# A gather held until the third one before it has landed, and one wait moved to the head of each group of gathers

## The chip, the cores and the metric

The program runs on one core of one Trainium2 chip. The metric is the device time of one execution in microseconds (us). The core has five engines with a queue of instructions each: TensorE (PE; its weight loads are shown apart, as PEld), VectorE (DVE), ScalarE (ACT), GpSimd (POOL) and SyncE (SP). An engine takes its instructions in order; engines wait for each other, and for transfers, on semaphores.

## The reference, cut

One graph layer: a graph attention (gnn), a gated mixing block (mix) and a mixture of eight experts (ffn), added to the input rows. 3125 nodes with 256 features, 50000 edges sorted by target node. The part that the change touches is the attention:

```python
h_prime = (x @ W + b).reshape(n, K, F_OUT)            # K = 8 heads of 32
h_src = jnp.sum(h_prime * a_src, axis=2)
h_trg = jnp.sum(h_prime * a_trg, axis=2)
e = leaky_relu(h_src[src] + h_trg[trg], 0.2)
exp_e = jnp.exp(e - jnp.max(e))
denom = segment_sum(exp_e, trg, n)
msg = h_prime[src] * (exp_e / (denom[trg] + 1e-10))[:, :, None]
out = segment_sum(msg, trg, n)
```

Then x = x + gnn(xn) + mix(xn), and x = x + ffn(layernorm(x)).

## The kernel before

Nodes lie in 25 tiles of 128 rows. The kernel first normalises and projects all nodes and writes each node's projected row, 256 features and 8 source scores, 1056 bytes, to a table in HBM (projected_rows).

The edges lie in 33 groups of 1536 (the last has 848). A group is 12 chunks of 128 edges (the last has 7), so there are 391 chunks. For each chunk GpSimd issues one indirect transfer that gathers 128 table rows, by the source nodes of its edges, into a slot of the buffer G. There are five slots, one group each. In the kernel before, all gathers of a slot count on one semaphore (gath), 16 for each landed gather.

All engines walk the groups in a fixed order that is written out by hand. Around group g:

- VectorE: messages(g) (L1206 one-hot matrix, L1216 maximum, L1218 rows times exponentials), collect(g - 1) (L1224, adds the sums of a group to its node tiles, then frees the slot: g_free), scores(g + 1) (waits until the group's gathers have landed, then L1175 adds up the target scores, L1177 the source scores, L1202 the leaky ReLU), window(g + 2) (L1158 to L1163, the operands of the next target products), and mix(t) for a node tile (L1320 to L1328).
- TensorE: targets(g + 1) (L757, the target scores of each edge, counted on hte_ready), out_features (L821), u_rows (L814, three increments of u_mm per tile), channels (L803), sums(g) (L768, counted on seg_ready), then two data-dependent branches that are rarely taken (more_sums, more_targets) and mixed_out (L828, counted on r_mm).
- ScalarE: exponentials (L489, L493), squares (L504, L506), batch_norm (L521), mixed_out (L527, which waits for r_mm).
- SyncE: one broadcast of a group's target numbers per group (L363, 384 KB), issued when a buffer is free.
- GpSimd: gather(grp) for all 33 groups, one after the other. Every wait there holds back all later gathers.

What sets the order of GpSimd's gathers (L431 to L447):

- Ahead of the first gather of a group: the slot is free (g_free), and the sums of the group three before are done (seg_ready at grp - 2).
- Ahead of the sixth (c == 5): the target products of the group before are done (hte_ready at grp).
- Ahead of the tenth (c == 9): the products u_rows of a node tile are done (u_mm).

The stage of the edge groups runs beside the mixing block, one node tile per group, from some 68 us to some 676 us. The experts follow: 56 steps on TensorE, ScalarE and VectorE, without GpSimd.

Of the kernel before, what the change touches and what calls it, by code (L numbers as in the profile page):

```python
# [45 lines left out]
CHUNKS = [EC] * (NG - 1) + [-(-LASTE // P)]  # L46
TSHIFT = P.bit_length() - 1
PAD_DST = -1000000
SLOTS = 5
# [3 lines left out]
XT = 8  # L53
MIX0 = 2
LEAD = 2
PARTS = 3
XS = 12

# [26 lines left out]
def need(eng, sem, count):  # L85

    if count > 0:
        eng.wait_ge(sem, count)
# [14 lines left out]
def program(nc, a, out):  # L103
    with ExitStack() as ctx:
# [3 lines left out]
        def sem(name):  # L108
            return ctx.enter_context(nc.semaphore(name))
# [148 lines left out]
        s = {}  # L258
# [15 lines left out]
        ):  # L274
            s.update({k: sem(k) for k in names_.split()})
        x_part = [sem(f"x_part{i}") for i in range((NT - 1) // XT)]
        gath = [sem(f"gath{i}") for i in range(SLOTS)]
        dstl = [sem(f"dstl{i}") for i in range(2)]
        x_back = [sem(f"x_back{i}") for i in range(XS)]
        w_raw = [sem(f"w_raw{i}") for i in range(2)]  # L280
# [1 line left out]
        def exps(par, chunks=EC):  # L282

            return b_seg[par][:, EXPS:EXPS + chunks * H].rearrange("p (c h) -> p c h", c=chunks)

        def rounds_of(t):

            if t == -1:
                return (0,), (1, 2)
            first_ = 3 * (t // 2 + 1)  # L290
            both = ((first_,), (first_ + 1,)) if t % 2 == 0 else ((first_ + 2,), ())
            return tuple(tuple(r for r in slot if r < ROUNDS) for slot in both)
# [120 lines left out]
        @block.gpsimd  # L413
        def _(pool):
            g = nc.gpsimd
            chain = Chain(pool, s["gchain"])
            g.memset(x_in[:, NT - 1, 0:F], 0.0).then_inc(s["x_pad"], 1)
            g.memset(src_l[:, NG - 1, :], 0).then_inc(s["edge_fill"], 1)
            g.memset(dst_l[:, NG - 1, :], PAD_DST).then_inc(s["edge_fill"], 1)
            g.memset(ones[:, :], 1.0).then_inc(s["consts"], 1)  # L420
            g.memset(ablk[:, :, :], 0.0).then_inc(s["consts"], 1)
            g.memset(ip[:, 1:MC + 1, :], 0.0).then_inc(s["consts"], 1)
            chain.link(g.memset(ident[:, :], 0.0))
            g.iota(row_i, pattern=[[1, P]], base=0, channel_multiplier=0).then_inc(s["consts"], 1)
            g.iota(col_i[:, :], pattern=[[0, 1]], base=0, channel_multiplier=1).then_inc(s["consts"], 1)
            g.affine_select(out=ident[:, :], in_=ident[:, :], compare_op=ALU.not_equal, fill=1.0, base=0,
                            pattern=[[-1, P]], channel_multiplier=1).then_inc(s["idn"], 1)
            g.memset(avg[:, :], 1.0 / P).then_inc(s["consts"], 1)
            g.memset(x_in[:, :, F:XP], 1.0).then_inc(s["consts"], 1)

            def gather(grp):  # L431
                slot, t = grp % SLOTS, grp - LEAD - MIX0
                need(pool, s["g_free"], grp - SLOTS + 1)
                if grp == 1:
                    pool.wait_ge(s["sw_mm"], 1)
                if grp == 2:
                    pool.wait_ge(s["var_mm"], 1)
                need(pool, s["seg_ready"], grp - LEAD)
                for c in range(CHUNKS[grp]):
                    if c == 5:  # L440
                        need(pool, s["hte_ready"], grp - LEAD + 2)
                    if c == 9 and 0 <= t < NT:
                        pool.wait_ge(s["u_mm"], 3 * t + 3)
                    g.indirect_dma_start(  # L444
                        out=G[slot][:, c, :], out_offset=None, in_=table[:, :],
                        in_offset=bass.IndirectOffsetOnAxis(ap=src_l[:, grp, c:c + 1], axis=0),
                    ).then_inc(gath[slot], 16)  # L447
            pool.wait_ge(s["edges"], 16 * 9)
            pool.wait_ge(s["tout"], 16 * NT)
            for grp in range(NG):  # L450
                gather(grp)

            pool.wait_ge(s["r_mm"], NT)
            g.memset(bo4, 0.0).then_inc(s["bo_clear"], 1)
# [220 lines left out]
        def _(pe):  # L675
# [77 lines left out]
            def per_edge(g):  # L753

                par, w = g % 2, PARTS * H
                for c in range(CHUNKS[g]):
# [226 lines left out]
        def _(dve):  # L983
# [182 lines left out]
            def parts_of(ch):  # L1166
                return b_hte[:, 0:ch * PARTS * H].rearrange("p (c j h) -> p c h j", c=ch, j=PARTS)

            def scores(g):

                ch, par = CHUNKS[g], g % 2
                z = zed[par][:, 0:ch, :]
                dve.wait_ge(gath[g % SLOTS], sum(16 * CHUNKS[i] for i in range(g % SLOTS, g + 1, SLOTS)))
                dve.wait_ge(s["hte_ready"], g + 1)
                V.tensor_reduce(z, parts_of(ch), AX.X, ALU.add).then_inc(s["z_part"], 1)  # L1175
                dve.wait_ge(s["z_part"], g + 1)
# [88 lines left out]
            link(V.memset(mxe[:, :, :], 0.0))  # L1265
            window(1)
            scores(0)


# [38 lines left out]
            link(V.tensor_tensor(tiny[:, 12:18], baff[:, 0, :], baff[:, 1, :], ALU.mult))  # L1308
            V.tensor_tensor(baff[:, 1, :], mixvec[:, 1, :], tiny[:, 12:18], ALU.subtract).then_inc(s["baff_ready"], 1)
            scores(1)  # L1310
            window(2)

# [39 lines left out]
            for g in range(1, NG):  # L1352
# [14 lines left out]
                if g + 1 < NG:  # L1367
                    scores(g + 1)
# [238 lines left out]
```

## Time and profile before

| | |
|---|---|
| median of 3 runs | 1174.09 us (1169.53 to 1175.2) |
| profiled execution | 1171.58 us, span 1169.7 us |
| busy: TensorE | 966.8 us, 83% of the span |
| busy: VectorE | 789.4 us, 67% |
| busy: ScalarE | 508.7 us, 43% |
| busy: GpSimd | 376.8 us, 32%, of it 373.4 us for the 391 gathers of L444 |
| moved by the gathers' queue | 52.88 MB of 89.34 MB |

A row of the timeline gives start, duration, engine, line, operation, output and input and how many instructions were merged; in brackets how long the engine had stood idle before it, and who released it. "remote" stands for a release that the trace can't put down to an engine of this core or to a known queue; "issue" for time in which the engine waited for nothing that the profile shows. Starts are in us from the start of the span. The ends of matmuls are modelled.

### The profile page before, as it was taken

What the parts mean: (1) busy time and instruction counts of PE and PEld (TensorE: products, weight loads), DVE (VectorE), ACT (ScalarE), POOL (GpSimd) and SP (SyncE); (2) the same over time, 40 slices, a digit from 0 to 9 for tenths busy, and PEclk for the clock granted to TensorE, in tenths of its full rate; (3) what the DMA queues carried; (4) which work ended last, traced back from release to release, by engine and by line L of the source; (5) the groups of instructions that cost most, each with busy time, mean ns of one, the idle gap of its engine ahead of it and who ended that gap; (6) DMA issues with size and microseconds to landing.
All of it is one profiled execution on the core that took longest, in us unless ns stands there. A gap on an engine that the chain in (4) does not pass through costs nothing.

```text
span 1169.7 us, 14947 instructions
## 1 busy us (share of the span) xinstructions
PE 966.8 (83%) x5195; PEld 830.1 (71%) x5195; DVE 789.4 (67%) x1394; ACT 508.7 (43%) x1016; POOL 376.8 (32%) x408
## 2 busy tenths in 40 slices
PE   0998488877887878788763458999999999999996
PEld 0776366766676767667652347889978899998986
DVE  6786558778598788688875875676555554554544
ACT  1200033433433433354422135656645666666663
POOL 0034756666666666666667200000000000000000
PEclk9997788889998899889887677999999999999999
DMA  7332434443434434334356310000000000000012
GB/s 209 115 89 72 136 97 113 125 116 107 116 110 124 117 114 112 106 115 126 106 167 184 94 55 1 1 1 1 28 1 1 27 28 1 28 1 1 1 37 74
DMA packets 51372, 89.34 MB, mean 76 GB/s; under 512 B 10455, under 2 KB 34347, under 8 KB 51278
## 3 DMA queue, kind: packets, MB, share of 16 engines
q0 software_dynamic: 18768, 52.88, 16.6%
q1 hardware_dynamic: 32509, 35.27, 9.5%
q8 instruction: 52, 0.85, 0.3%
q14 instruction: 43, 0.34, 0.1%
HBM read 81.42 MB, written 6.68 MB: 75 GB/s over the span
## 4 chain that ended last, share of the span: by engine, by line
PE 50%; DVE 24%; issue 9%; another core or an unknown queue 8%; ACT 6%; DVEq 2%; DMA 1%; SPq 0%; ACTq 0%; POOL 0%; POOLq 0%
PE bank L888 12%; PE bank L889 11%; PE bank L890 11%; DVE G L1218 4%; DVE U L1326 4%; PE bank L814 2%; PE bank L698 2%; PE bank L768 2%; PE bank L727 2%; DVE oh L1206 2%; ACT junk L506 2%; PE bank L803 1%; DVE sums L1224 1%; PE bank L955 1%
## 5 line engine op out<-in xcount | busy, mean ns | idle before, releaser
L444 POOL DMA_INDIRECT G<-projected_rows,src_l x391 | 373.4, 955 | 279.0 <-issue 108.4
L1489 DVE TENSOR_TENSOR hil<-hid,hil 128x1024 fp32r<-128x1024 f32 (+2 forms) x112 | 121.9, 1089 | 201.5 <-ACT hil L639 201.4
L768 PE MATMUL bank<-G,oh 128*128 128x264 f32 x782 | 196.8, 411 | 37.0 <-DVE G L1218 32.1
L631 ACT ACTIVATE hid<-bank,faff 128x512 f32<-128x512 f32 (+2 forms) x224 | 158.9, 722 | 151.3 <-PE bank L890 149.3
L768 PEld LDWEIGHTS bank<-G,oh 128*128 128x128 f32 x782 | 157.7, 204 | 70.4 <-DVE G L1218 35.8
L888 PE MATMUL bank<-ew,hil 128*128 128x256 f32 (+1 forms) x400 | 113.5, 284 | 1.5 <-DVE feat_rows L1501 1.5
L889 PE MATMUL bank<-ew,hil 128*128 128x256 f32 (+1 forms) x400 | 113.2, 283 | 0.0
L890 PE MATMUL bank<-ew,hil 128*128 128x256 f32 (+1 forms) x400 | 113.0, 283 | 0.0
L639 ACT CAST hil<-hid 128x1024 fp32r<-128x1024 f32 (+2 forms) x112 | 105.2, 939 | 9.9 <-ACT hid L631 0.4
L1218 DVE TENSOR_TENSOR G<-G,bank 128x3072 f32<-128x3072 f32 (+1 forms) x33 | 109.1, 3305 | 0.0
L888 PE MATMUL bank<-frh,ew 128*128 128x512 f32 (+2 forms) x224 | 85.7, 383 | 9.9 <-DVE frl L1465 9.8
L803 PE MATMUL bank<-feat_rows,wqkv 128*128 128x256 f32 (+1 forms) x312 | 75.1, 380 | 22.5 <-ACT TT L521 15.9
L1501 DVE SCALAR_TENSOR_TENSOR feat_rows<-bank,gate,feat_rows 128x256 f32<-128x256 f32 (+1 forms) x200 | 83.2, 475 | 5.7 <-PE bank L890 4.5
L889 PE MATMUL bank<-frl,ew 128*128 128x512 f32 (+2 forms) x224 | 84.0, 375 | 0.0
L1326 DVE RECIPROCAL U<-U 128x512 f32<-128x512 f32 x25 | 83.8, 3353 | 0.0
L890 PE MATMUL bank<-frh,ew 128*128 128x512 f32 (+2 forms) x224 | 83.6, 373 | 0.0
L803 PEld LDWEIGHTS bank<-feat_rows,wqkv 128*128 128x128 f32 x312 | 58.6, 194 | 33.1 <-ACT TT L521 17.7
L888 PE MATMUL bank<-hil,ew 128*128 128x512 f32 (+2 forms) x224 | 82.0, 366 | 0.0
L890 PE MATMUL bank<-hil,ew 128*128 128x512 f32 (+2 forms) x224 | 81.8, 365 | 0.0
L889 PE MATMUL bank<-hil,ew 128*128 128x512 f32 (+2 forms) x224 | 81.6, 364 | 0.0
L888 PEld LDWEIGHTS bank<-ew,hil 128*128 128x128 f32 (+1 forms) x400 | 75.6, 189 | 3.1 <-issue 1.9
L889 PEld LDWEIGHTS bank<-ew,hil 128*128 128x128 f32 (+1 forms) x400 | 75.5, 189 | 1.2
(292 smaller groups left out, 1620.4 us busy)
## 6 DMA issues: line engine op xcount, KB each, us to landing
dstb<-targets SPq DMA_DIRECT2D x32, 384.0 KB
G<-projected_rows,src_l POOLq DMA_INDIRECT x391
projected_rows<-sums SPq DMA_DIRECT2D x25, 132.0 KB, 2.8
x_in<-in_x SPq DMA_DIRECT2D x3, 1024.0 KB, 8.5
U<-in_x SPq DMA_DIRECT2D x24, 128.0 KB
out<-feat_rows SPq DMA_DIRECT2D x24, 128.0 KB
TT<-in_W SPq DMA_DIRECT2D x8, 256.0 KB
wqkv<-in_W SPq DMA_DIRECT2D x8, 256.0 KB
```

The lines of the kernel that those rows point to most:

```text
L444: g.indirect_dma_start(out=G[slot][:, c, :], out_offset=None, in_=table[:, :], in_offset=bass.IndirectOffsetOnAxis(ap=src_l[:, grp, c:c + ...
L631: A.activation(hid[layer][:, m, 0:cols], bank[2 * layer + m][:, 0:cols], ACT.Relu, bias=faff[:, 2 * layer + 1, j:j + 1], scale=faff[:, 2 * ...
L639: A.copy(hidh[layer][par][:, :, 0:cols], hid[layer][:, :, 0:cols]).then_inc(hi, 1)
L768: ins = T.matmul(b_seg[g % 2][:, 0:ROW], oh[g % 2][:, c, :], G[g % SLOTS][:, c, :], start=(c == 0), stop=(c == ch - 1))
L803: ins = T.matmul(b_z[:, i * 256:i * 256 + cols], wqkv[:, k, c * P:(c + 1) * P], FM[:, k, start:start + cols], start=(k == 0), stop=(k == K ...
L888: T.matmul(out_, lh, rh, start=(k == 0), stop=False)
L889: T.matmul(out_, lh, rl, start=False, stop=False)
L890: return T.matmul(out_, ll, rh, start=False, stop=(k == KC - 1))
L1218: V.tensor_tensor(m3, m3, exps(par, ch)[:, :, :, None].broadcast_to([P, ch, H, DH]), ALU.mult).then_inc(s["msg_ready"], 1)
L1326: link(V.reciprocal(vbuf[par], vbuf[par]))
L1489: V.tensor_tensor(hidl[layer][par][:, :, 0:cols], hid[layer][:, :, 0:cols], hidh[layer][par][:, :, 0:cols].bitcast(F32), ALU.subtract).the ...
L1501: ins = V.scalar_tensor_tensor(out=m, in0=y.rearrange("p (c n) -> p c n", c=KC), scalar=gate[0:rows, t, e:e + 1], in1=m, op0=ALU.mult, op1 ...
```

## The change

- The five semaphores gath become fifteen, three for each slot. Chunk c of a group counts on number c modulo 3.
- Each gather waits until the gather three before it has landed. For the first three chunks of a group these are the last three of the group before.
- The first gather of a group waits for the target products of the group before (hte_ready at grp), as the sixth did. The wait for seg_ready and that at the sixth gather are gone; those for g_free, at the tenth gather for u_mm, and for groups 1 and 2 stay.
- scores(g) on VectorE waits for three semaphores where it waited for one.

```diff
+WAYS = 3
-        gath = [sem(f"gath{i}") for i in range(SLOTS)]
+        gath = [[sem(f"gath{i}_{j}") for j in range(WAYS)] for i in range(SLOTS)]
+        def landed(grp, way):
+            return 16 * sum(len(range(way, CHUNKS[i], WAYS)) for i in range(grp % SLOTS, grp + 1, SLOTS))
 ...
-                need(pool, s["seg_ready"], grp - LEAD)
+                need(pool, s["hte_ready"], grp)
                 for c in range(CHUNKS[grp]):
-                    if c == 5:
-                        need(pool, s["hte_ready"], grp - LEAD + 2)
                     if c == 9 and 0 <= t < NT:
                         pool.wait_ge(s["u_mm"], 3 * t + 3)
+                    if c < WAYS and grp:
+                        pool.wait_ge(gath[(grp - 1) % SLOTS][c], landed(grp - 1, c))
+                    elif c >= WAYS:
+                        pool.wait_ge(gath[slot][c % WAYS], landed(grp - SLOTS, c % WAYS) + 16 * (c // WAYS))
                     g.indirect_dma_start(
                         out=G[slot][:, c, :], out_offset=None, in_=table[:, :],
                         in_offset=bass.IndirectOffsetOnAxis(ap=src_l[:, grp, c:c + 1], axis=0),
-                    ).then_inc(gath[slot], 16)
+                    ).then_inc(gath[slot][c % WAYS], 16)
 ...
-                dve.wait_ge(gath[g % SLOTS], sum(16 * CHUNKS[i] for i in range(g % SLOTS, g + 1, SLOTS)))
+                for way in range(WAYS):
+                    dve.wait_ge(gath[g % SLOTS][way], landed(g, way))
                 dve.wait_ge(s["hte_ready"], g + 1)
```

## Rows read from the trace of the kernel before

**Rows 1.** The page, part 1: busy us, share of the span, instructions.

```profile
PE 966.8 (83%) x5195; PEld 830.1 (71%) x5195; DVE 789.4 (67%) x1394; ACT 508.7 (43%) x1016; POOL 376.8 (32%) x408
```

**Rows 2.** Busy time by stretch: length, then PE, PEld, DVE, ACT, POOL, clock, DMA share, GB/s.

```profile
169.14:465.77 296.63, 246.53 (x1220) 205.57 (x1218) 238.81 (x308) 119.61 (x323) 192.41 (x202) 0.92 0.41 116
465.77:595.28 129.51, 99.26 (x496) 82.64 (x496) 105.84 (x150) 54.32 (x161) 82.25 (x87) 0.89 0.40 113
329.92:346.16 16.24, 14.09 (x75) 11.54 (x74) 14.02 (x19) 6.68 (x20) 10.34 (x11) 1.00 0.42 117
561.23:578.25 17.02, 12.99 (x66) 10.74 (x66) 14.80 (x21) 7.01 (x23) 10.77 (x12) 0.90 0.39 112
```

**Rows 3.** Waits from 160 to 600 us: waiter, releaser, us, times, longest.

```profile
ACT feat_rows L527 <- remote: 129.3, 20, 14.3
POOL G L444 <- issue: 82.2, 270, 0.3
POOL G L444 <- remote: 36.6, 15, 3.1
...
DVE zed L1175 <- remote: 9.3, 2, 6.7
```

**Rows 4.** Timeline of GpSimd: first and last gather of a group, first of the next.

```profile
239.15 0.95 POOL L444 DMA_INDIRECT G<-projected_rows,src_l  x1 [3.07 <-remote]
...
253.11 0.95 POOL L444 DMA_INDIRECT G<-projected_rows,src_l  x1 [0.30 <-issue]
256.94 0.94 POOL L444 DMA_INDIRECT G<-projected_rows,src_l  x1 [2.87 <-DVEq L1257]
```

**Rows 5.** Timeline of TensorE and ScalarE around the same group change.

```profile
249.17 1.89 PE L828 MATMUL bank<-wres,oT 128*128 128x256 f32 x8
250.90 0.45 PE L757 MATMUL bank<-hsel,ohT 128*128 128x24 bf16 x12
256.31 0.37 ACT L527 COPY feat_rows<-bank 128x256 f32<-128x256 f32 x1 [10.06 <-remote]
...
257.71 5.25 PE L814 MATMUL bank<-ip,TT_odd 128*128 128x256 f32 x12
...
262.99 0.60 ACT L506 ACTIVATE junk<-bank 128x512 bf16<-128x512 f32 x1 [0.45 <-PE bank L814]
```

**Rows 6.** Timeline of the start, 122 to 157 us, groups 2 to 4.

```profile
122.16 1.97 PE L803 MATMUL bank<-feat_rows,wqkv 128*128 128x256 f32 x8
128.73 0.94 POOL L444 DMA_INDIRECT G<-projected_rows,src_l  x1 [0.30 <-issue]
132.00 0.46 DVE L1175 TENSOR_REDUCE zed<-bank 128x96 f32<-128x288 f32 x1 [4.64 <-remote]
143.71 0.94 POOL L444 DMA_INDIRECT G<-projected_rows,src_l  x1 [0.30 <-issue]
148.04 1.02 ACT L521 ACTIVATE TT<-bank,baff 128x256 f32<-128x256 f32 x2 [14.34 <-remote]
149.12 0.49 DVE L1224 SCALAR_TENSOR_TENSOR sums<-bank,above,sums 128x264 f32 x1 [8.82 <-remote]
149.17 0.94 POOL L444 DMA_INDIRECT G<-projected_rows,src_l  x1 [4.53 <-remote]
...
155.84 0.45 PE L757 MATMUL bank<-hsel,ohT 128*128 128x24 bf16 x12
156.56 0.94 POOL L444 DMA_INDIRECT G<-projected_rows,src_l  x1 [1.44 <-PE bank L757]
```

**Rows 7.** Busy time by stretch, without and with a broadcast of target numbers.

```profile
366.00:368.50 2.50, 2.50 (x7) 2.02 (x6) 1.43 (x5) 0.97 (x3) 1.89 (x3) 0.50 0.44 123
368.50:371.00 2.50, 2.50 (x13) 2.13 (x12) 1.45 (x6) 2.09 (x8) 1.89 (x3) 0.99 0.77 247
```

**Rows 8.** Timeline at 344.64 us, and the DMA queues with packets from 342 to 346.

```profile
344.64 0.37 ACT L527 COPY feat_rows<-bank 128x256 f32<-128x256 f32 x1 [4.16 <-remote]
...
q0 software_dynamic: 77, 0.19, 17.0%
```

## The prediction

> **What bounds the kernel now.** I read the page's busy shares first. TensorE is busy for 83% of the span, VectorE for 67%, GpSimd for 32% [rows 1]. No engine is full over the span, so the stage of the edge groups has to be read by itself, because the change touches nothing else. From the first full group (messages of group 3, at 169.14 us) to group 20 a group takes 296.63 / 17 = 17.45 us; from there to group 27 it takes 129.51 / 7 = 18.50 us [rows 2]. An undisturbed group takes 16.24 us, in which VectorE is busy for 14.02 us, and in the second stretch, where VectorE also adds the bias rows, 17.02 us [rows 2]. So the two stretches hold 17 x 1.21 + 7 x 1.48 = 31 us that VectorE alone does not explain.
>
> The waits of this stretch say where it goes [rows 3]. ScalarE's copy at L527, which needs only the product of L828 from TensorE, waits 129.3 us in 20 of its 24 turns, and the trace puts the release down to no engine but to an unknown queue. GpSimd waits 36.6 us in 15 turns in the same way. Follow one group. GpSimd issues its twelve gathers from 239.15 to 253.11, one every 1.25 to 1.27 us, then stands still until 256.94 [rows 4]. TensorE has finished L828 at 249.17 + 1.89 = 251.06 and L757 at 251.35, yet ScalarE starts L527 at 256.31, 5.25 us later. In the next run of gathers, six us after its first, ScalarE starts L506 at 262.99, 0.03 us after the end of L814 (257.71 + 5.25 = 262.96) [rows 5]. So the same two engines hand over in 0.03 us in the first half of a run of gathers and in 5 us at its end. The handover comes 3.20 us after the start of the last gather. A gather lands about that long after its start: VectorE's L1175, which waited for the last gather of group 2 (started 128.73), began at 132.00, after 3.27 us [rows 6].
>
> My reading: **TensorE's finished work becomes visible late while a run of gathers is in flight, and all of it when the last gather of the run has landed.** GpSimd then waits for TensorE's sums at the head of the next group, sees them only because it has itself stopped, and so a group costs 15 us of gathers and 2.8 us of standstill: 256.94 - 239.15 = 17.79 us [rows 4], the mean period of the stage (426.14 / 24 = 17.76 us [rows 2]). The worst place is the start. Groups 2 and 3 are 24 gathers without a pause (the last starts at 143.71). ScalarE has been free for L521 since its wait of 14.34 us began, at 133.70; TensorE had finished L803 at 124.13; L521 starts at 148.04. VectorE's L1224 lost 8.82 us to the same hold [rows 6].
>
> **The change part by part.** (1) *Each gather waits for the gather three back.* Unhindered, three gathers are 3 x 1.25 = 3.75 us apart. A gather is seen landed 3.27 us after its start [rows 6], and GpSimd restarts 0.27 us after the event that it waited for (L757 ends at 156.29, the gather starts at 156.56 [rows 6]), or 0.63 us after ScalarE's release (256.94 against 256.31 [rows 4, 5]). So the limit lies between 3.54 us (it never holds anything) and 3.90 us (it holds every gather, 1.30 us each instead of 1.25). The edge targets' broadcast, once per group, makes it bind: the DMA share goes from 0.44 to 0.77 for 2.5 us [rows 7], which is 0.8 us of extra work ahead of the gathers then in flight. A group's gathers thus take 15.0 us at best and 12 x 1.30 + 0.8 = 16.4 us at worst, and with a restart of 0.27 us 16.7 us. I take 16.7, the upper end, because the 0.63 us was seen at an ordinary group's start. What is queued behind each new wait is every later gather; who waits for those is L1175 of the same group, then the exponentials, the messages and the sums.
>
> What the limit buys cannot be read from this trace, as no run of gathers here is held. Nothing piles up in the transfers themselves: the last of a run's twelve gathers still lands 3.27 us after its start [rows 6]. What grows along a run is only how far GpSimd's program may be ahead of the landings: from the second gather of a group to the last nothing stops it but two waits that are mostly met. TensorE's handovers go from 0.03 us (6 us into a run) to 5 us (its end) in the same time [rows 4, 5]. With the limit the program is never more than three gathers ahead. I take it that the handovers then stay near their early value. The bounds of that step are everything (31 us in the two stretches) and nothing.
>
> Here the Trainium skill prices the handover itself. "TensorE: Matmul & The Clock Gate", section "The cost: per-tile semaphore tail", has increments of TensorE serialise at some 26 ns each. The 0.03 us of L506 agrees, the 5.25 us of L527 does not [rows 5]. By the page's price both stretches would run at VectorE's own pace, with a gain of 31 us there instead of the sum below.
>
> (2) *The wait for the target products moves from the sixth gather to the first; the wait for the sums goes.* Ahead of gather 1 GpSimd now needs L757 of the group in front, which TensorE runs after the sums that it needed before. All twelve gathers stand behind it, where seven did. If handovers are prompt, L757 comes once per VectorE period, and a run of 16.4 us fits. If they are not, this is the loss below. (3) *Two more waits ahead of L1175*: today, with two, L1175 shows a wait in 2 of the turns, 9.3 us in all [rows 3], both for other work that is late; I put the new ones at 0. At one issue gap of 0.30 us each (82.2 / 270 [rows 3]) they would cost 24 x 0.6 = 14 us.
>
> The sum, against the profiled execution's 1171.58 us: first stretch 17 x (17.45 - 16.7) = 12.8 us; second stretch, where VectorE's 17.02 us is above 16.7, 129.51 - 7 x 17.02 = 10.4 us; start, VectorE's 8.8 us of the 14.3, as the later of the two to be served. Together 32.0 us, so 1139.6 us. The median of the runs shown, 1174.09, is 2.5 us above the profiled one, so **1142 us**. What is late next is VectorE, and it then sets the end. This case's own range: 31 + 14.3 us of gain gives 1129; a third of the sum gives 1164.
>
> **The rivals.** *Slower: handovers still come only with the last landing.* For: the release at 256.31 fits the landing of the last gather, not GpSimd's end of work at 254.06, and under the limit two or three gathers are in flight as they are now. Then L757, too, is held, and a group can't start before it. Its place is group 4: five of its gathers were issued from 149.17, ahead of the wait that ended at 156.56 [rows 6]; now they come after it, 5 x 1.25 = 6.3 us later, and as GpSimd sets the period this is not made up. Each later group adds the 0.27 us from L757 to GpSimd, 24 x 0.27 = 6.5 us. That is 1174 + 13 = 1187 us, and with gathers at 1.30 us another 24 x 0.6 = 14 us, 1201 us. It decides if L527 keeps waiting 6 us a turn. Against: six us into a run, with gathers in flight, a handover took 0.03 us [rows 5].
>
> *No change: the limit does not do what it says.* If a landing is seen after 3.27 us and GpSimd reacts in 0.27 us, gathers never wait. GpSimd's standstill of 2.8 us per group stays, only under another name, and the five late gathers of group 4 are regained where the sixth gather's wait falls away. 1170 to 1179 us.
>
> *No gain, as the holds are missing code.* TensorE passes two data-dependent branches per group (more_sums, more_targets); if its next instructions come late, it stops in the middle of a series of matmuls, and no throttle of gathers helps. Only the shift at group 4 would remain, 1174 + 6.3 = 1180 us. Against: L527 is released at 344.64, and from 342 to 346 the only queue with packets is that of the gathers [rows 8]. The Trainium skill, "Runtime: NRT & Kernel Launch", section "Instruction fetch mechanics", has a taken branch out of the fetched pages stall an engine until the code is fetched; the trace shows such packets elsewhere and none here.
>
> **How the numbers follow.** Faster as worked out: 0.52 (range 1129 to 1164). Slower by late handovers: 0.26 (1187, to 1201). No change: 0.17. Missing code: 0.05 (1180, counted half as no change). 0.5% of 1174 is 6 us, about what a measurement of this kernel can tell from no change. So, with a little of the first case falling within the bound, faster 0.51, same 0.20, slower 0.29. The range for 8 in 10 takes in the first case but its lowest few us, the unchanged case and the slower one without its dearest end: 1131 to 1192 us.
>
> **What would show it.** Right: L527's wait falls from 129 us to under 50 us, the gap between gathers at a group's head goes from 3.8 us to under 2 us, the two stretches fall to some 284 and 119 us, and L521's wait of 14.3 us at the start shrinks. Wrong: L527 still starts some 3.2 us after the last gather of each group (then 1187), or gathers stand more than 1.30 us apart (then nearer 1201). The weakest step is that prompt handovers follow from a limit of three in flight.

## The result, and the profile after

The changed kernel is slower: 1182.38 us against 1171.74 (medians of 10 runs each), a ratio of **1.0097 (95% interval 1.0061 to 1.0132)**. Its own runs lie between 1175.2 and 1189.56 us; the profiled one, 1176.5 us with a span of 1174.7, is near their lower end, so the trace shows only some 5 of the 10.6 us.

The busy times are those of before [rows 1], so no engine got more work. Page, part 1, of the kernel after:

```profile
PE 969.7 (83%) x5195; PEld 830.5 (71%) x5195; DVE 790.1 (67%) x1394; ACT 509.8 (43%) x1016; POOL 379.0 (32%) x408
```

The two stretches of the edge groups (messages of group 3 to 20, and 20 to 27), busy time by stretch with the columns of [rows 2]:

```profile
168.16:477.57 309.41, 254.92 (x1232) 208.96 (x1229) 239.38 (x308) 121.30 (x326) 195.15 (x205) 0.88 0.40 112
477.57:603.89 126.32, 98.55 (x486) 82.12 (x485) 105.75 (x149) 52.67 (x153) 81.04 (x85) 0.88 0.41 114
```

The first stretch takes 12.8 us more than before (309.41 against 296.63 [rows 2]), the second 3.2 us less. VectorE's work is the same (239.38 us against 238.81): what grew is waiting. The granted clock of the first stretch is lower too (0.88 against 0.92), but that does not make the loss: the kernel with the limit alone (e1 below) takes 296.49 us for the same groups at 0.89. The waits from 160 to 600 us (waiter, releaser, us, times, longest), against [rows 3]; the copy of mixed_out is L534 now, L513 is the squares (L506 before), L504 the copy of out_features (L497 before), L1328 VectorE's sum of the squares (L1320 before), L1183 the scores (L1175 before):

```profile
POOL G L451 <- issue: 81.5, 248, 1.2
ACT feat_rows L534 <- remote: 57.4, 7, 10.5
DVE tiny L1328 <- ACT junk L513: 37.5, 15, 10.1
ACT oT L504 <- remote: 35.5, 10, 5.4
...
POOL G L451 <- remote: 23.8, 13, 3.1
POOL G L451 <- DMA G<-projected_rows,src_l: 23.2, 22, 1.9
POOL G L451 <- DVEq L1265: 22.5, 8, 3.7
...
DVE zed L1183 <- DMA G<-projected_rows,src_l: 5.4, 5, 1.5
```

Three things can be read here. The limit does hold gathers: 22 times, 23.2 us. The copy that stood out before waits less for "remote" (57.4 us instead of 129.3). But the late releases did not go; they moved to L504 (35.5 us) and, through the squares, to VectorE, whose L1328 waits 37.5 us for ScalarE. Adding up all rows of this view with the releaser "remote", from 160 to 600 us, gives 203.5 us in 53 waits before and 151.7 us in 45 after. That sum is the measure of late releases used below.

What such a release looks like now, with TensorE's matmuls (timeline, group 6):

```profile
195.78 0.59 PE L835 MATMUL bank<-wres,oT 128*128 128x256 f32 x2
...
201.74 0.25 PE L764 MATMUL bank<-hsel,ohT 128*128 128x24 bf16 x3
...
203.19 0.24 PE L764 MATMUL bank<-hsel,ohT 128*128 128x24 bf16 x3 [0.55 <-issue]
203.24 0.95 POOL L451 DMA_INDIRECT G<-projected_rows,src_l  x1 [0.30 <-issue]
...
204.60 0.18 PE L764 MATMUL bank<-hsel,ohT 128*128 128x24 bf16 x1 [1.16 <-issue]
...
206.02 0.22 PE L764 MATMUL bank<-hsel,ohT 128*128 128x24 bf16 x2 [0.49 <-issue]
...
206.18 0.37 ACT L534 COPY feat_rows<-bank 128x256 f32<-128x256 f32 x1 [10.01 <-remote]
```

The product that the copy needs was recorded as ended at 196.4. The copy starts 9.8 us later, 2.94 us after the start of the group's last gather (203.24), as in [rows 4, 5]. And TensorE itself crawls: the twelve small matmuls of L764, 0.45 us in one piece elsewhere [rows 5], are spread over 4.5 us, with nothing that they wait for in the trace. So here TensorE itself gets on slowly while gathers follow each other. That is not so in every run of gathers: from 160 to 600 us TensorE's gaps ahead of L764 with no releaser add up to 18.6 us, while the kernel without order waits (e5 below) shows none ahead of the same matmuls.

The trace also records when each semaphore was raised, and this shows what is late. Three products of TensorE that ended at 194.65 (sums), 196.38 (mixed_out) and 201.63 us (channels) have their semaphores raised at 206.06, 206.15 and 206.24 us. So it is TensorE's increments that are held, and they come out one after the other, in the order of the products; the consumers start within 0.2 us of them.

The start of group 4 (against [rows 6]):

```profile
143.97 0.95 POOL L451 DMA_INDIRECT G<-projected_rows,src_l  x1 [0.30 <-issue]
...
148.04 1.02 ACT L528 ACTIVATE TT<-bank,baff 128x256 f32<-128x256 f32 x2 [13.89 <-remote]
...
149.12 3.78 PE L810 MATMUL bank<-feat_rows,wqkv 128*128 128x256 f32 x8 [11.74 <-ACT TT L528]
...
152.69 0.52 PE L764 MATMUL bank<-hsel,ohT 128*128 128x24 bf16 x12
...
153.48 0.95 POOL L451 DMA_INDIRECT G<-projected_rows,src_l  x1 [8.57 <-PE bank L764]
```

The hold ends at the same 148.04 as before. Group 4's first gather now stands behind L764 and starts at 153.48 instead of 149.17. From there to the first gather of group 31 (27 groups, 324 gathers) the kernel before took 627.31 - 149.17 = 478.14 us, 1.476 us per gather; after it is 644.36 - 153.48 = 490.88 us, **1.515 us per gather**. The gathers run out 16.2 us later; here are the last gather and the last messages, after:

```profile
670.67 0.94 POOL L451 DMA_INDIRECT G<-projected_rows,src_l  x1 [0.30 <-issue]
...
680.76 2.01 DVE L1226 TENSOR_TENSOR G<-G,bank 128x1792 f32<-128x1792 f32 x1
```

and before:

```profile
654.46 0.95 POOL L444 DMA_INDIRECT G<-projected_rows,src_l  x1 [0.30 <-issue]
...
673.36 2.01 DVE L1218 TENSOR_TENSOR G<-G,bank 128x1792 f32<-128x1792 f32 x1
```

Before, 18.9 us lay between the two; 8.8 us of that slack took up part of the delay, and the last messages come 7.4 us late. The rest of the span was 2.4 us shorter in this execution (493.9 against 496.3 us).

### The profile page after: what moved, and what is told of

It is laid out like the page before. It is cut to its first block, busy times and chain, and to the rows that moved or that the text cites. A ratio compares the mean times of both kernels' runs of the same rounds, so it can differ in the third digit from the quotient of the medians.

```text
span 1174.7 us, 15009 instructions
## 1 busy us (share of the span) xinstructions
PE 969.7 (83%) x5195; PEld 830.5 (71%) x5195; DVE 790.1 (67%) x1394; ACT 509.8 (43%) x1016; POOL 379.0 (32%) x408
## 4 chain that ended last, share of the span: by engine, by line
PE 50%; DVE 24%; issue 9%; another core or an unknown queue 6%; ACT 5%; DMA 2%; DVEq 1%; POOL 1%; SPq 0%; ACTq 0%; POOLq 0%
PE bank L895 12%; PE bank L896 11%; PE bank L897 11%; DVE G L1226 4%; DVE U L1334 4%; PE bank L775 3%; PE bank L705 2%; PE bank L734 2%; PE bank L821 2%; DVE oh L1214 2%; ACT junk L513 2%; PE bank L810 1%; DMA G<-projected_rows,src_l 1%; POOL G L451 1%
## 5 line engine op out<-in xcount | busy, mean ns | idle before, releaser
L895 PE MATMUL bank<-frh,ew 128*128 128x512 f32 (+2 forms) x224 | 84.5, 377 | 9.9 <-DVE frl L1473 9.8
L897 PE MATMUL bank<-frh,ew 128*128 128x512 f32 (+2 forms) x224 | 82.0, 366 | 0.0
```

The costliest lines, as they stand in the source:

```text
L895: T.matmul(out_, lh, rh, start=(k == 0), stop=False)
L897: return T.matmul(out_, ll, rh, start=False, stop=(k == KC - 1))
```

## The experiments

Two questions: which part of the change costs the time, and why three in flight did not make TensorE's handovers prompt. In the diffs, lines of GpSimd's gather() only; the times are medians, each with the kernel before of the same set of runs.

**The parts alone, and other limits.** e1 is the kernel after with the old order waits:

```diff
-                need(pool, s["hte_ready"], grp)
+                need(pool, s["seg_ready"], grp - LEAD)
                 for c in range(CHUNKS[grp]):
+                    if c == 5:
+                        need(pool, s["hte_ready"], grp - LEAD + 2)
```

> The limit of three in flight alone: the kernel after, but a group again begins on the sums of the group three before (seg_ready), and the wait for the target products of the group in front stands ahead of the sixth gather, as in the kernel before. Theory A (the whole change is slower because all twelve gathers now stand behind L757: group 4's gathers began at 153.48 us instead of 149.17, and the gathers never regain it): this kernel is as fast as the one before, 1168 to 1175 us, and group 4's first gather starts by 150 us. Theory B (the limit costs the time: the 391 gathers stand 1.31 us apart inside a group instead of 1.25, so VectorE meets gathers that have not landed): this kernel is as slow as the whole change, 1179 to 1186 us. Theory of the prediction, if it is to be saved (the limit makes TensorE's handovers prompt and the moved wait spoils it): 1140 to 1160 us.

e2 is the kernel before with the moved wait:

```diff
-                need(pool, s["seg_ready"], grp - LEAD)
+                need(pool, s["hte_ready"], grp)
                 for c in range(CHUNKS[grp]):
-                    if c == 5:
-                        need(pool, s["hte_ready"], grp - LEAD + 2)
```

> The moved wait alone: the kernel before, with one semaphore per slot and no limit, but a group begins on the target products of the group in front, and the waits for the sums and at the sixth gather are gone. Theory A (all gathers behind L757 cost the time): 1179 to 1186 us, as the whole change, with group 4's first gather near 153.5 us. Theory B (the limit costs the time): 1168 to 1175 us, as before. Either way, if late handovers do not depend on the number in flight, ScalarE's copy of mixed_out keeps waiting over 80 us between 160 and 600 us.

e3 and e4 are the kernel after with `WAYS = 2` and `WAYS = 4`.

> The kernel after with a limit of two gathers in flight instead of three. A gather is seen landed some 3.3 us after its start, so two in flight give one per 1.7 us, 12 x 1.7 = 20 us a group against VectorE's 16.2: the gathers set the pace, 29 groups x 20.4 us from 153 us on, 1235 to 1290 us. Theory of the prediction (fewer in flight, prompter handovers): the copy of mixed_out starts within 1 us of the end of its product in most groups. Rival (handovers are late whenever any gather is under way): it still starts with the landing of a gather, 2.6 to 3.5 us after the start of one, and late by 2 us or more in ten groups or more.

> The kernel after with a limit of four gathers in flight instead of three. Four unhindered gathers are 5 us apart, over the 3.3 us from start to landing, so the limit should hardly hold a gather. Theory A (the moved wait costs the time): as the whole change, 1179 to 1186 us. Theory B (the limit costs it): back to 1168 to 1175 us, gathers 1.25 us apart.

Measured: the limit alone 1169.57 us, ratio 0.999 (0.996 to 1.002); the moved wait alone 1173.78, 1.0039 (1.0017 to 1.0061); with four in flight 1174.6, 1.0053 (1.003 to 1.0075); with two 1258.03, 1.0779 (1.0738 to 1.082). So theory A holds for less than half of the loss, and theory B by itself for none: **the moved wait costs 0.4%, and the limit of three adds some 0.5% only beside the moved wait.** The slack at the end of the gathers fits this, though no run tests it by itself: the last gather starts 5.5 us later than before in e1 (659.98 us), which costs nothing, 12.4 us later in e2 (666.87 us) and 16.2 us later in the whole change. In e2 group 4 starts at 155.34, 6.2 us later than before, and 27 groups take 640.18 - 155.34 = 484.84 us, 0.25 us more each. The prediction's rival had 6.3 and 0.27.

The kernel with two in flight settles another point. In its waits from 160 to 600 us "remote" does not occur at all; the rows that answer to [rows 3] and, below, the copy in the timeline:

```profile
POOL G L451 <- DMA G<-projected_rows,src_l: 161.5, 185, 2.7
...
ACT feat_rows L534 <- PE bank L835: 1.7, 1, 1.7
```

```profile
238.98 0.94 POOL L451 DMA_INDIRECT G<-projected_rows,src_l  x1 [0.79 <-DMA G<-projected_rows,src_l]
...
240.02 1.89 PE L835 MATMUL bank<-wres,oT 128*128 128x256 f32 x8
...
241.50 0.95 POOL L451 DMA_INDIRECT G<-projected_rows,src_l  x1 [1.58 <-DMA G<-projected_rows,src_l]
...
242.75 0.94 POOL L451 DMA_INDIRECT G<-projected_rows,src_l  x1 [0.30 <-DMA G<-projected_rows,src_l]
...
243.46 0.38 ACT L534 COPY feat_rows<-bank 128x256 f32<-128x256 f32 x1
```

The copy no longer waits (no bracket): TensorE's product is there when ScalarE comes to it, in the midst of gathers. The gathers, 1.73 us apart on average, now set the time. So gathers do hold TensorE's handovers, as the prediction had it, and holding the gathers back does free them. What is it that must be held back: the number in flight, or their rate?

**No order waits, and gathers at a set distance.** e5 takes both order waits out of the kernel before:

```diff
-                need(pool, s["seg_ready"], grp - LEAD)
                 for c in range(CHUNKS[grp]):
-                    if c == 5:
-                        need(pool, s["hte_ready"], grp - LEAD + 2)
```

> The kernel before without the waits for the sums and for the target products on GpSimd: its gathers wait only for a free slot and, at the tenth, for u_rows; no limit in flight. Theory H (TensorE's handovers are held while gathers follow each other at 1.25 us, and a stop of about one landing time, 3 us, is what lets them through): the 2.8 us stop at the head of each group stays, only under the name of the slot's release, the copy of mixed_out is still late by 2 us and more in most groups, 1165 to 1178 us. Rival (the head's waits themselves cost the time, since GpSimd waits there for late sums): gathers run ahead until the slots are full, the period falls to VectorE's 16.2 us, 1140 to 1155 us.

The expectations of this part count lateness in another way than the table below: for seven handovers of TensorE, the time from the later of its product's end and the consumer's being free to the consumer's start, summed from 140 to 600 us (154 us in the kernel before). The two sums do not rank the kernels alike: e6 has more than the kernel before by that one (170 us) and less by the table's (155.3 against 203.5).

The next ones are e5 with a pause ahead of each gather, a memset of n elements per partition on a tile of its own, once or several times (e6: 8 elements once; e7 twice; e8 three times; e9: 64 elements; e11: 96; e10: 128; e16: 150):

```diff
+                    for _ in range(times):
+                        g.memset(pause[:, :], 0.0).then_inc(s["paced"], 1)
+                        paces[0] += 1
+                        pool.wait_ge(s["paced"], paces[0])
                     g.indirect_dma_start(
```

> As the kernel without GpSimd's two order waits, but each gather is preceded by one tiny memset on GpSimd that it waits for: a pause of some 0.1 to 0.2 us per gather, with no look at what has landed. Theory R (what counts is the room between gathers, not the limit): handovers begin to come promptly as the spacing grows from 1.25 towards the 1.6 us at which the limit of two made all of them prompt; here with 1.35 to 1.45 us some are prompt and the total lateness of TensorE's handovers between 140 and 600 us falls from 154 us to under 100 us. Theory N (what counts is that never more than two gathers are between start and landing): at 1.4 us spacing 2.3 are on average, and the lateness stays near 150 us.

> As the one before with two memsets, one after the other, ahead of each gather: some 1.5 to 1.6 us from gather to gather. 12 x 1.55 = 18.6 us a group, so GpSimd sets the pace, 1190 to 1230 us. Theory R: handovers late by over 1 us in fewer than ten places between 140 and 600 us. Theory N: as long as three gathers overlap now and then, the copy of mixed_out stays late in most groups.

> As before with three memsets: some 1.65 to 1.8 us from gather to gather, the spacing of the kernel with two in flight (1.6 us) without its limit. 12 x 1.7 = 20.4 us a group, 1235 to 1300 us. Theory R: no late handovers, as with the limit of two. If handovers are late here, it was the limit by landings and not the spacing that made them prompt.

> No order waits, no limit, one memset of 64 elements ahead of each gather: a gather 0.95 + memset 0.15 + 0.27 us, 1.37 us apart. At 1.34 us TensorE's handovers were late in 29 places, at 1.50 us in none (but for the waits for gathers). Theory R (the room between gathers decides, with a threshold between): if it lies below 1.37 us, no late handover and 12 x 1.37 = 16.4 us a group, near VectorE's 16.2: 1130 to 1150 us, faster than both kernels. If it lies above, as at 1.34 us: 1200 to 1230 us.

> As the one before with 96 elements: 0.95 + 0.18 + 0.27 = 1.40 us. It places the threshold between the two others: 1140 to 1155 us if 1.40 us is enough, 1180 to 1225 us if not.

> As the one before with 128 elements: 0.95 + 0.20 + 0.27 = 1.42 us from gather to gather. Theory R, threshold below 1.42 us: no late handover, 12 x 1.42 = 17.0 us a group, 1150 to 1165 us, faster than both kernels. Threshold between 1.42 and 1.50 us: late handovers still, 1180 to 1220 us.

> No order waits, one memset of 150 elements ahead of each gather: some 1.46 us apart, between the 1.44 us at which handovers were still late in 32 places (1177 us) and the 1.50 us at which none was (1189 us, the gathers then being the bound). Theory F: if 1.46 us is enough, the gathers' 391 x 0.04 = 16 us less than at 1.50 us show in the time: 1170 to 1176 us, level with the kernel before, since it also gives a gather 17.76 / 12 = 1.48 us on average. If it is not enough: 1172 to 1185 us with late handovers. Neither beats the kernel before by more than 0.5%.

And e17 is the kernel after without its wait for hte_ready: the limit of three and nothing else.

> The limit of three in flight without any order wait at a group's head: the kernel after without its wait for the target products. Free slots, u_rows and the limit are all that hold a gather. Theory of the prediction (three in flight is enough for prompt handovers, and it was the moved wait that hid it): VectorE's pace, 1130 to 1155 us. Theory F (three in flight lets the gathers go 1.30 us apart, and handovers need 1.46): as the kernel without order waits paced at 1.34 us, 1200 to 1235 us.

| kernel | gathers apart inside a run (median) | per gather, groups 4 to 31 | "remote" waits, 160 to 600 us | time, us | ratio |
|---|---|---|---|---|---|
| before | 1.25 | 1.476 | 203.5 in 53 | | 1 |
| after | 1.25 (mean 1.33) | 1.515 | 151.7 in 45 | 1182.38 | 1.0097 |
| e5 no order waits | 1.25 | 1.586 | 289.1 in 62 | 1245.19 | 1.0665 |
| e17 limit of three alone | 1.25 (mean 1.29) | 1.596 | 220.6 in 47 | 1232.58 | 1232.58 / 1175.74 = 1.048 |
| e6 | 1.34 | 1.605 | 155.3 in 35 | 1229.72 | 1.0497 |
| e9 | 1.39 | 1.606 | 197.7 in 49 | 1219.98 | 1.031 |
| e11 | 1.42 | 1.557 | 194.1 in 43 | 1208.32 | 1.0243 |
| e10 | 1.44 | 1.498 | 152.1 in 42 | 1176.58 | 0.9988 |
| e16 | 1.46 | 1.492 | 0 | 1170.96 | 0.9994 |
| e7 | 1.50 | 1.542 | 0 | 1188.66 | 1.0155 |
| e8 | 1.67 | 1.694 | 0 | 1242.37 | 1.0617 |
| e3 limit of two | 1.71 | 1.734 | 0 | 1258.03 | 1.0779 |

(The means in brackets leave out gaps over 2.4 us. The four runs of e17 lie between 1196 and 1237 us, with the traced one at 1231; its ratio is that of the medians. Those of e5 lie between 1225 and 1255 us, with the traced one at 1225. Each count of late releases is from one traced execution.)

**It is the rate.** At 1.44 us from gather to gather 42 releases are late, at 1.46 us not one, and the pause takes no regard to what has landed. Theory R had expected the lateness to fall step by step to under 100 us at 1.34 us; it does not. The table's sum falls from 289.1 to 155.3 us at the first step, lies between 152 and 198 us up to 1.44 us, and is nothing at 1.46 (by the sum of the expectations it is 170 us for e6 and 142 for e10). So there is a threshold near 1.45 us. Below it, issuing gathers more slowly makes the kernel faster: 1245 us at 1.25 us, 1171 us at 1.46. At the threshold itself the time does not jump: e10, with 42 late releases, has a ratio of 0.9988 and e16, with none, 0.9994, and the ten runs of e10 lie between 1168.87 and 1183.67 us. The limit of three, by itself, leaves the gathers at 1.25 us with a stop now and then, 1.29 us on average, and its median is near that of the kernel paced at 1.34 us, as expected of theory F; the prediction's theory (1130 to 1155 us) falls here, as even the fastest run takes 1196 us. Outside their ranges came e10 (1176.58 us, expected 1180 at least for late releases) and e7 (1188.66, expected 1190 at least), both a little faster.

Theory N, that no more than two gathers may be in flight, needs the time from start to landing, and [rows 6] does not give it: the row of L1175 has "remote" as its releaser, and L1175 also waits for TensorE's target products. By the record of the semaphores that one, hte_ready, was raised at 131.90 us, 0.1 us before L1175 started, for a product that had ended at 122.31. The gather's own packets had ended by 131.21. So the 3.27 us of [rows 6] is one of the late releases and not a landing. Where a gather's landing does release VectorE, in each of the groups 1 to 21 of e16, it comes 2.73 to 2.85 us after the start of the group's last gather; one of them (timeline):

```profile
184.49 0.95 POOL L448 DMA_INDIRECT G<-projected_rows,src_l  x1 [0.27 <-issue]
...
187.22 0.46 DVE L1179 TENSOR_REDUCE zed<-bank 128x96 f32<-128x288 f32 x1 [1.55 <-DMA G<-projected_rows,src_l]
```

By the packets of the gathers' queue a gather of 128 rows lands 2.45 us after its start (the median; 2.43 to 2.46 in all kernels here that gather whole rows), some later. Counted with these landings, a gather of groups 4 to 30 starts while two or more others are in flight 73 times of 324 in e16, where no release is late, and 38 times in e6, where 35 are. So theory N is out.

How long an unbroken run holds TensorE's increments shows at the start of e5, with 33 gathers from 114.48 to 154.55 (timeline):

```profile
132.14 0.38 PE L765 MATMUL bank<-G,oh 128*128 128x264 f32 x1 [0.32 <-issue]
...
151.75 1.02 ACT L518 ACTIVATE TT<-bank,baff 128x256 f32<-128x256 f32 x2 [18.52 <-remote]
...
152.82 3.61 PE L800 MATMUL bank<-feat_rows,wqkv 128*128 128x256 f32 x8 [20.30 <-issue]
...
154.55 0.94 POOL L441 DMA_INDIRECT G<-projected_rows,src_l  x1 [0.30 <-issue]
...
161.10 1.02 ACT L518 ACTIVATE TT<-bank,baff 128x256 f32<-128x256 f32 x2 [8.33 <-remote]
...
161.19 0.49 DVE L1221 SCALAR_TENSOR_TENSOR sums<-bank,above,sums 128x264 f32 x1 [21.34 <-remote]
```

TensorE stands for 20.3 us, but not for want of a clear path of its own: its L800 needs the bank that ScalarE's L518 empties, and starts 0.05 us after the end of L518 (152.77), as the same instruction in the kernel after is put down to ScalarE (11.74 us). ScalarE had waited 18.52 us for a product that TensorE had ended at 123.49. VectorE waits 21.3 us and gets the sums of L765 28.7 us after they were done (132.52). The last release comes 6.55 us after the start of the last gather, where it was 4.3 us after 24 gathers and 3.2 us after twelve [rows 5, 6]. The longer the run, the longer the debt, that is, the finished work whose increments are still to come. e5's expectation was wrong with both theories: neither the 2.8 us stop stayed nor did the free run help. The order waits that look like lost time at the head of a group are what keeps gathers from running on.

The other side of the threshold, e16 (timeline, then waits from 160 to 600 us):

```profile
241.97 0.95 POOL L448 DMA_INDIRECT G<-projected_rows,src_l  x1 [0.27 <-issue]
...
242.92 0.24 POOL L445 MEMSET pause<- 128x150 f32 x1
...
243.43 0.96 POOL L448 DMA_INDIRECT G<-projected_rows,src_l  x1 [0.27 <-POOL pause L445]
```

```profile
ACT oT L501 <- PE bank L825: 40.9, 14, 4.9
...
DVE zed L1179 <- DMA G<-projected_rows,src_l: 31.0, 22, 2.7
...
ACT feat_rows L531 <- PE bank L832: 4.6, 7, 1.9
```

In this kernel L501 is the copy of out_features, after L825, and L531 that of mixed_out, after L832. ScalarE's waits now end with the product itself, and VectorE waits in 22 turns for gathers instead: 12 x 1.49 = 17.9 us of gathers a group against its 16.24 [rows 2]. That is why the prompt kernel is no faster than the one before. In that one twelve gathers and the stop take 12 x 1.476 = 17.7 us: **the stop at a group's head is time that the gathers' rate owes**, as the runs with pauses and order waits below bear out. None of the traced kernels that gather all rows got below 1.476 us per gather.

**What is counted.** e12 and e13 are e5 with smaller gathers from group 5 on: half the bytes of each row, and half the rows (the rest of each slot keeps old data, so both leave out half of the messages' input).

```diff
-                        out=G[slot][:, c, :], out_offset=None, in_=table[:, :],
+                        out=G[slot][:, c, :] if grp < SLOTS else G[slot][:, c, ROW // 2:ROW], out_offset=None,
+                        in_=table[:, :] if grp < SLOTS else table.rearrange("n (a b) -> (n a) b", a=2)[:, :],
```

```diff
+                rows = P if grp < SLOTS else P // 2
 ...
-                        out=G[slot][:, c, :], out_offset=None, in_=table[:, :],
-                        in_offset=bass.IndirectOffsetOnAxis(ap=src_l[:, grp, c:c + 1], axis=0),
+                        out=G[slot][0:rows, c, :], out_offset=None, in_=table[:, :],
+                        in_offset=bass.IndirectOffsetOnAxis(ap=src_l[0:rows, grp, c:c + 1], axis=0),
```

> The kernel without order waits (1245 us, gathers 1.25 us apart), but from group 5 on each gather brings 128 half rows of 528 bytes in place of whole ones, of the wrong half of the nodes: same number of gathers, rows and increments, half the bytes. Theory of bytes (TensorE is held because the transfers' data or the DMA queues are full): the handovers become prompt and the time falls below 1170 us. Theory of rows (it is held by something counted per gather or per row): handovers as late as with whole rows, 1215 to 1250 us.

> The kernel without order waits, but from group 5 on each gather brings 64 whole rows instead of 128 (the other half of each chunk keeps old data); as many gathers, half the rows. Spacing as GpSimd makes it, 1.25 us or less. Theory per row (TensorE is held when rows come faster than some 128 per 1.47 us): 64 rows per 0.8 to 1.25 us are below that, handovers prompt from group 5 on, VectorE sets the pace: 1130 to 1165 us. Theory per gather (each gather costs the same whatever it carries): late as with whole rows or more, 1215 to 1260 us.

Neither helps: 1254.19 us with half the bytes (306.1 us of remote waits in 62), 1285.79 us with half the rows (355.0 us in 49), against 1245.19 for e5; as ratios to the kernel before in the same set 1.0663, 1.0973 and 1.0665. Both are above what had been expected for no help. With 64 rows GpSimd is done a little sooner, so the gathers come 1.21 us apart instead of 1.25, and TensorE is held longer still. **The hold goes by the gather, not by its rows or bytes.** The Trainium skill, "SBUF — State Buffer", section "Who interferes with whom", has it that a DMA never contends with a compute engine. For the data of a transfer these runs agree, as half the bytes change nothing. What gathers do hold here is not the data of TensorE but its increments: with the same work on TensorE they come up to 28 us late at the start of e5 and within 0.4 us between 225 and 260 us of e16, and only the distance of the gathers differs.

**Pauses with the order waits kept.** e14 is the kernel before with the pause of e6, e18 with that of e9, and e15 with that of e7, but in groups 0 to 3 alone.

> The kernel before with its order waits, and one memset ahead of each gather: 1.34 us apart instead of 1.25, so a group's twelve take 1.1 us longer. Theory F (TensorE's handovers need some 1.47 us per gather on average, and the 2.8 us stop at the head of a group is what the twelve gathers lack of it: 12 x 1.47 = 17.6 us): the stop shrinks by about 1 us to 1.7 us, the period stays at 17.6 to 17.9 us, 1168 to 1177 us. Theory S (the stop is one landing time, 2.8 us, whatever the spacing): the period grows by 1.1 us, 29 groups, 1195 to 1206 us.

> The kernel before, with two memsets ahead of each gather in groups 0 to 3 only: there 1.50 us apart. Groups 2 and 3 are the 24 gathers without a stop at which ScalarE waited 14.3 us for TensorE. With all gathers 1.50 us apart the messages of group 3 came at 163.9 us instead of 169.1. Theory F: the hold at the start is gone and the rest is as before, 3 to 6 us faster, 1162 to 1168 us against 1168 to 1171. Rival (later groups give the gain back, as their gathers now start later): 1168 to 1174 us.

> The kernel before with its order waits and one memset of 64 elements ahead of each gather, 1.39 us apart, where 1.34 us gave 0.9942 of the time before. Theory F (with the stop at the head, a group's twelve gathers together need some 17.6 us, so it does not matter how they share them): 0.990 to 0.997 of the kernel before. If the order waits cost a fixed stop, twelve gathers at 1.39 us make 0.6 us more per group, 17 us: 1.00 to 1.01.

e14 takes 1163.89 us, **0.9942 (0.9921 to 0.9964)**, and e18 1170.53 us, 0.9948 (0.9928 to 0.9967): both a little faster than the kernel before, and the only ones here whose interval lies below 1. Theory S would have made e14 over 20 us slower. Per gather e14 takes 1.481 us, as before: the pause was paid out of the stop. e14 came out some 4 us better than theory F had it; in its profiled execution the gain lies in the last groups (messages of group 27 at 592.72 us against 595.28, the last ones at 662.92 against 673.36), and why there is not settled. In e18 a gather takes 1.504 us and the last messages come at 674.85 us, later than before, so its trace does not show where its gain comes from. e15 gains nothing, 1.0019 (1.0001 to 1.0036). Its messages of group 3 come at 163.73 us instead of 169.14, but those of group 4 at 186.41 instead of 185.38: what is gained at the start is given back at once, once the gathers go at 1.25 us again.

## Why the prediction was wrong

It forecast 1142 us and faster; it is 1182 us and slower. The measured time lies in the range, but only because the range reached to the rival on the other side.

- **The reading of the trace: right in the main, not in how the hold ends.** Gathers hold TensorE's handovers: at 1.46 us apart, the twelve gathers are all there is of a group's length, and no release is late. But the hold does not simply end with the last landing. The prediction's own rows had 4.33 us from the last of 24 gathers to the release (143.71 to 148.04 [rows 6]), over its 3.27 us for a landing; after 33 gathers it is 6.55 us. And the 3.27 us was itself a late release: a landing is seen after 2.8 us (e16).
- **The step that failed: that "the limit of three" keeps the program near the state in which a handover took 0.03 us.** The prediction had the numbers against it. Even with its 3.27 us, gathers 1.25 us apart are 3.27 / 1.25 = 2.6 in flight, all along a run, and with the 2.8 us of e16 they are 2.2: a limit of three changes little, and the prediction's own bounds for it (3.54 to 3.90 us against 3.75) said so. "What grows along a run" was not the number ahead of the landings, as those kept pace. What grows is a debt that depends on the rate, and e17 shows that the limit leaves the gathers too close: 1.29 us apart on average where 1.46 are needed, with 220.6 us of late releases.
- **The stop of 2.8 us was taken for a loss to be saved.** It is that debt being paid: without the order waits the kernel takes 1245 us. The gain of 12.8 and 10.4 us in the two stretches became a loss of 12.8 and a gain of 3.2. Of the start's 8.8 us, 1.0 came (messages of group 3 at 168.16 instead of 169.14).
- **The slower rival was right in place and price, and nearly in its mechanism (the hold is not bound to the last landing); it had been given 0.26.** Its place (group 4, 6.3 us) and its price (0.27 us a group) were measured in e2 as 6.2 and 0.25 us; the gathers' distance of 1.30 us was 1.33 on average. Its 1187 us is near the 1182 measured by luck in part: with the gathers as far apart as they were, its own sum was 1201. What it left out is the slack of 18.9 us between the last gather and the last messages, which takes up part of what the gathers lose.
- **The added waits ahead of the scores at 0: held.** L1183 waits 5.4 us in 5 turns, each for a gather that lands after VectorE is free.
- **No change, as the limit does nothing: half right.** Alone it does nothing that can be measured (e1: 0.999). Beside the moved wait it does.
- **Missing code: out.** The same branches of TensorE stand in e16, and nothing is held; and from 196 to 206 us of the kernel after, where TensorE crawls, the gathers' queue is the only one with packets. The Trainium skill's price for TensorE's increments ("TensorE: Matmul & The Clock Gate", "The cost: per-tile semaphore tail", some 26 ns) is of the order of what the trace has there for a whole handover: with no remote release left, the 17 copies L501 in which ScalarE waited begin 0.6 us late in all after the end of L825, 0.036 us each. But the gain of 31 us that the prediction drew from prompt handovers did not follow, as the rate of gathers that makes them prompt takes 17.9 us a group.

What stays open: what a gather on GpSimd and TensorE's increments share; why the threshold lies where it does; why e14 and e18 gain what they gain; and why the changed kernel's runs are spread over 14 us.

## What to carry to other kernels

Before you count on a limit of n in flight, divide the time from start to landing by the distance of the starts: if the quotient is below n, the limit will hold little, whatever it is meant for (here 2.2 against 3, and 22 gathers held between 160 and 600 us). Take that time from a wait that the trace puts down to the transfer: a consumer that waits for two things may have been held by the other. An idle stretch that ends together with the waits it seems to cause may be a debt of the work before it; slow that work down by steps and see whether the idle time shrinks by as much, before you take it for a gain. And a wait that is moved to the head of a queue costs the work that used to run ahead of it, once, plus its reaction time at every turn.

## What the runs showed of the hardware

- TensorE's semaphore increments are held while GpSimd issues indirect gathers less than about 1.46 us apart: 42 late releases at 1.44 us, none at 1.46 (one traced execution each). They come late in the order of the products. In a run of 33 gathers at 1.25 us one came 28 us after its product's end.
- A gather of 128 rows of 1056 bytes lands 2.45 us after its start by its packets (median), and VectorE sees it after 2.8 us (e16).
- The hold depends neither on the bytes of a gather (528 instead of 1056 a row: 1254 us against 1245) nor on its rows (64 instead of 128: 1286 us). A gather of 64 rows keeps GpSimd busy nearly as long as one of 128: 0.91 us on average over a kernel in which 331 of 391 had 64, against 0.957.
- A tiny memset that GpSimd waits for, ahead of each gather, adds 0.09 us to the distance (8 elements, 1.34 against 1.25 us), and up to 0.21 us with 150 elements: a way to set the rate of gathers finely.
